# A transformer layer on one core: inverse norms by way of DRAM for four more units, step 0 weighed in three passes, another order of the last feed-forward steps

## The edit

Weighing and buffers: step 0 lists its tiles with the 128-column one first, and its columns from 128 on are split and weighed in three passes; `prob_hi` and `prob_lo` get two buffers in turn; `wo_hi` and `wo_lo` keep one, and are written at another place. Norms: only the first two units are spread by TensorE, the other four take the way over DRAM, and their `normalise` stands in head 0; key units are written raw to `k_norm` and multiplied in place. In the final layer norms the variance goes to GpSimd before the negated mean is computed. In the experts' end both last `up` stand ahead of the two `down`, and both halves' `down_ahead` ahead of the first `turn_result`.

```diff
-    ((0, 0, 0, 512), (0, 3, 512, 128), (0, 1, 640, 384)),
+    ((0, 0, 512, 512), (0, 3, 0, 128), (0, 1, 128, 384)),
...
-PARTED = {1: 0, 3: 0, 4: 128}
+PARTED = {0: 128, 1: 0, 3: 0, 4: 128}
...
+SPREAD = 2
...
-        wo_hi, wo_lo = sb("wo_hi", [P, 2, G, D], F32R), sb("wo_lo", [P, 2, G, D], F32R)
+        wo_hi, wo_lo = sb("wo_hi", [P, G, D], F32R), sb("wo_lo", [P, G, D], F32R)
...
-        prob_hi, prob_lo = sb("prob_hi", [P, 1024], F32R), sb("prob_lo", [P, 1024], F32R)
+        prob_hi, prob_lo = sb("prob_hi", [P, 2, 1024], F32R), sb("prob_lo", [P, 2, 1024], F32R)
...
         def raw_of(t):
+            if UNITS[t] < 0:
+                return k_norm[:, UNITS[t] + KVH, :]
             return raws[FRONT_PAIR[t] if t < len(FRONT) else 0]
...
         def rinv_of(t, b):
-            if t < len(FRONT):
+            if t < SPREAD:
                 return late_ps if b else early_ps
             return rinv_all[:, b * QB:(b + 1) * QB]
...
-            for j in range(2, H):
-                g, hg = divmod(j - 2, G)
-                if j == 2:
+            for t in range(SPREAD, len(UNITS)):
+                if UNITS[t] == -KVH + 1:
                     load_wq(1)
-                    load_wo(1)
...
-                elif hg == 0 and g + 1 < KVH:
+                elif g >= 0 and hg == 1 and g + 1 < KVH:
                     load_wo(g + 1)
...
-                if m >= 1:
-                    user = next(u for u in range(n) if parted(u) == m - 1 and is_parted(u))
+                if m >= 2:
+                    user = next(u for u in range(n) if parted(u) == m - 2 and is_parted(u))
                     act.wait_ge(weighted.sem, weighted.at(user))
...
-                if g + 1 < KVH and hg == 2 and i == 3:
-                    wo_hi_part(g + 1)
+                if g >= 1 and hg == 0 and i == 4:
+                    wo_hi_part(g)
...
-            norm_both(-3)
-            front_variance(5)
-            norm_both(-2)
             if is_parted(0):
                 prob_lo_part(0)
-            norm_both(-1)
+            front_variance(5)
...
                 if i == 0:
+                    if h == 0:
+                        norm_both(-3)
...
                     if n == 1:
                         wo_lo_part(0)
-                    if g + 1 < KVH and hg == 1:
+                        norm_both(-2)
+                    if g >= 1 and hg == 1:
+                        wo_lo_part(g)
+                    if g + 1 < KVH and hg == 2:
                         k_lo(g + 1, 1)
...
                     add(n, 1)
+                    if h == 0:
+                        norm_both(-1)
...
-                    if g + 1 < KVH and hg == 3:
-                        wo_lo_part(g + 1)
...
-                nc.vector.tensor_scalar(minus_mean[:, k, tiles], mean_var[:, k, tiles, 0], -1.0, None, ALU.mult)
                 nc.vector.tensor_scalar(var_eps[:, k, tiles], mean_var[:, k, tiles, 1], LN_EPS, None,
                                         ALU.add).then_inc(norm_var.sem, 1)
+                nc.vector.tensor_scalar(minus_mean[:, k, tiles], mean_var[:, k, tiles, 0], -1.0, None,
+                                        ALU.mult).then_inc(norm_minus.sem, 1)
...
             project_front(-3, 7)
-            front_spread(2)
...
             score(0)
-            front_spread(3)
...
             score(1)
-            front_spread(4)
             score(2)
...
-                if n == 0:
-                    front_spread(5)
...
             for step in range(LAST, NSTEPS):
                 up(0, step)
-                down(0, step - 2)
+            for step in range(LAST - 2, NSTEPS - 2):
+                down(0, step)
...
             down_last(0)
-            down_ahead(0, 1)
+            for d in range(DC):
+                down_ahead(d, 1)
             turn_result(0)
-            down_ahead(1, 1)
             down_last(1)
```

More of the change, by code:

```diff
@@ L41 @@
 STEP_WIDTH = (1024, 1024, 512, 1024, 1024)
-STEP_MASKS = (((0, 1, 128), (512, 2, 128)), (), ((0, 2, 256),), (), ((0, 2, 128), (512, 1, 128)))
+STEP_MASKS = (((0, 2, 128), (512, 1, 128)), (), ((0, 2, 256),), (), ((0, 2, 128), (512, 1, 128)))
 STEP_ADDS = (
-    ((0, (0, 128), 0, "copy"), (0, (128, 512), 128, 640), (0, (384, 512), 512, None)),
+    ((0, (0, 128), 512, "copy"), (0, (128, 512), 640, 128), (0, (384, 512), 0, None)),
     ((1, (0, 512), 0, 512),),
@@ L236, in layer @@
         wkv = [capped[:, n, :].rearrange("p (c k) -> p c k", c=DC) for n in range(2)]
-        wkv_hi = [w.rearrange("p (c k) -> p c k", c=DC) for w in (oT_hi[:, 0, :], prob_hi[:])]
-        wkv_lo = [w.rearrange("p (c k) -> p c k", c=DC) for w in (oT_lo[:, 0, :], prob_lo[:])]
+        wkv_hi = [w.rearrange("p (c k) -> p c k", c=DC) for w in (oT_hi[:, 0, :], prob_hi[:, 0, :])]
+        wkv_lo = [w.rearrange("p (c k) -> p c k", c=DC) for w in (oT_lo[:, 0, :], prob_lo[:, 0, :])]
         xT = prob_sum
@@ L255, in raw_of, with raw_before @@
         def raw_of(t):
+            if UNITS[t] < 0:
+                return k_norm[:, UNITS[t] + KVH, :]
             return raws[FRONT_PAIR[t] if t < len(FRONT) else 0]
+        def raw_before(t):
+            return t - 1 if t > len(FRONT) else None
         def before(t):
@@ L388, in layer @@
         norm_var = signal("norm_var", NB)
+        norm_minus = signal("norm_minus", NB)
         norm_rstd = signal("norm_rstd", NB)
@@ L447, in load_wo @@
                 sp.dma_start(wo_raw[:], dram["wo"][g]).then_inc(wo_in.sem, 16)
-            for j in range(2, H):
-                g, hg = divmod(j - 2, G)
-                if j == 2:
+            for t in range(SPREAD, len(UNITS)):
+                if UNITS[t] == -KVH + 1:
                     load_wq(1)
-                    load_wo(1)
-                elif hg == 2 and g + 2 < KVH:
+                g, hg = divmod(UNITS[t] - 2, G)
+                if g >= 0 and hg == 2 and g + 2 < KVH:
                     load_wq(g + 2)
-                elif hg == 0 and g + 1 < KVH:
+                elif g >= 0 and hg == 1 and g + 1 < KVH:
                     load_wo(g + 1)
-                u, t = j - 2, nth(j)
+                u = t - SPREAD
                 sp.wait_ge(q_rinv_done.sem, q_rinv_done.at(t))
@@ L516, in inverse_root @@
                 pool.wait_ge(q_var_done.sem, q_var_done.at(t))
-                if 1 <= t <= len(FRONT):
+                if 1 <= t <= SPREAD:
                     pool.wait_ge(q_spread.sem, q_spread.at(NB * (t - 1) + NB - 1))
-                elif t > len(FRONT):
-                    pool.wait_ge(rinv_out.sem, rinv_out.at(t - 1 - len(FRONT)))
+                elif t > SPREAD:
+                    pool.wait_ge(rinv_out.sem, rinv_out.at(t - 1 - SPREAD))
                 nc.gpsimd.tensor_tensor(q_rinv[:], q_var[:], minus_half[:], ALU.pow).then_inc(q_rinv_done.sem, 1)
@@ L567, in _ @@
                     pool.wait_ge(norm_rstd.sem, norm_rstd.value(k, b))
+                    pool.wait_ge(norm_minus.sem, norm_minus.value(k, b))
                     nc.gpsimd.tensor_tensor(norm_shift[:, k, tiles], minus_mean[:, k, tiles], rstd[:, k, tiles],
@@ L580, in leave_unit @@
                 square, whole = square_of(t)[:, cols], src
-                if t >= len(FRONT):
+                if t >= SPREAD:
                     square = square.rearrange("p (i c) -> p c i", i=HALF)
@@ L585, in leave_unit @@
                 nc.scalar.activation(square, whole, ACT.Square).then_inc(q_squared.sem, 1)
-                if before(t) is not None:
-                    act.wait_ge(q_normed.sem, q_normed.at(NB * before(t) + b))
+                if raw_before(t) is not None:
+                    act.wait_ge(q_normed.sem, q_normed.at(NB * raw_before(t) + b))
                 gamma = gammas[:, 1:2] if j < 0 else gammas[:, 0:1]
@@ L643, in wo_hi_part @@
                 act.wait_ge(wo_in.sem, wo_in.at(g))
-                if g >= 2:
-                    act.wait_ge(out_projected.sem, out_projected.at(4 * G * (g - 1) - 1))
-                nc.scalar.activation(wo_hi[:, g % 2], wo_raw[:], ACT.Copy).then_inc(wo_hi_done.sem, 1)
+                if g >= 1:
+                    act.wait_ge(out_projected.sem, out_projected.at(4 * G * g - 1))
+                nc.scalar.activation(wo_hi[:], wo_raw[:], ACT.Copy).then_inc(wo_hi_done.sem, 1)
             def tanh(n):
@@ L651, in tanh @@
                 if n == 2:
-                    act.wait_ge(q_normed.sem, q_normed.at(NB * 4 + 1))
+                    act.wait_ge(q_normed.sem, q_normed.at(NB * nth(1) + 1))
                 if n >= 3:
@@ L669, in exp @@
                 if n == 2:
-                    act.wait_ge(q_normed.sem, q_normed.at(NB * 3 + 1))
+                    act.wait_ge(q_normed.sem, q_normed.at(NB * nth(0) + 1))
                 if n >= 3:
@@ L683, in prob_hi_part @@
                 act.wait_ge(exp_done.sem, exp_done.at(n))
-                if m >= 1:
-                    user = next(u for u in range(n) if parted(u) == m - 1 and is_parted(u))
+                if m >= 2:
```

(21 more changed lines are left out.)

## The computation

```python
q = _rmsnorm(q, q_gamma)
k = _rmsnorm(k, k_gamma)
attn = jnp.einsum('bhtd,bhsd->bhts', q, k) * SCALE
attn = CAP * jnp.tanh(attn / CAP)
attn = jnp.where(causal, -jnp.inf, attn)
attn = jax.nn.softmax(attn, axis=-1)
out = jnp.einsum('bhts,bhsd->bhtd', attn, v)
...
x = _layernorm(x + out @ wo.T)
...
def _expert_apply(xf, w1, b1, w2, b2):
    return jnp.maximum(xf @ w1 + b1, 0.0) @ w2 + b2
# 2 shared experts, averaged; 32 routed ones, each weighed by its gate (top 6 of 32)
x = _layernorm(x + shared_out + routed_out)
```

## Baseline

| | |
|---|---|
| median of 3 runs | 659.67 us |
| the profiled execution's own time | 660.38 us |
| its span | 658.5 us |
| PE busy | 642.3 us (98%) |
| DVE (VectorE) busy | 499.0 us (76%) |
| ACT (ScalarE) busy | 409.5 us (62%) |
| POOL (GpSimd) busy | 83.8 us (13%) |
| chain that ended last | PE 88%, DVE 7%, issue 2%, ACT 2%, POOL 1% |

### Its profile

How to read it: one execution, slowest core, us unless ns; L and a number is a source line. 1 busy time by engine, 2 the same in 40 slices (tenths; PEclk the granted TensorE clock), 3 DMA queues, 4 the chain that set the end, 5 groups by cost and what they waited for, 6 DMA issues and landing times.

```text
span 658.5 us, 10189 instructions
## 1 busy us (share of the span) xinstructions
PE 642.3 (98%) x3230; PEld 528.7 (80%) x3230; DVE 499.0 (76%) x971; ACT 409.5 (62%) x511; POOL 83.8 (13%) x118
## 2 busy tenths in 40 slices
PE   8999999999999999999999999999999999999994
PEld 5887788888888888888887667888888888888873
DVE  3565898889988999889889986766666666666665
ACT  6578978789787988879776554333333333333333
POOL 1232022220222112220220300000000000000001
PEclk9999999999999999999999999999999999999999
DMA  6000121101210101101120100111111111111101
GB/s 255 33 1 32 33 65 35 30 35 34 65 33 1 65 34 34 32 2 33 33 84 1 33 0 25 48 48 48 48 48 48 48 48 48 48 48 48 48 25 64
DMA packets 23941, 28.60 MB, mean 43 GB/s; under 512 B 6240, under 2 KB 20704, under 8 KB 23904
## 3 DMA queue, kind: packets, MB, share of 16 engines
q1 hardware_dynamic: 23344, 27.75, 13.7%
q10 hardware_dynamic: 560, 0.39, 0.2%
HBM read 27.03 MB, written 1.11 MB: 43 GB/s over the span
## 4 chain that ended last, share of the span: by engine, by line
PE 88%; DVE 7%; issue 2%; ACT 2%; POOL 1%; DVEq 0%; POOLq 0%; ACTq 0%
PE psum_attn L1365 63%; PE psum_attn L1641 19%; PE psum_attn L1411 4%; DVE res L1031 1%; DVE prob_sum L987 1%; PE psum_attn L1429 1%; ACT prob_hi L688 1%; DVE key_sum L1011 1%; DVE stats L1195 1%; POOL rstd L564 1%; DVE prob_lo L901 1%; PE psum_attn L1361 1%; ACT k_norm L789 0%; DVE wq_lo L901 0%; PE psum_attn L1621 0%
## 5 line engine op out<-in xcount | busy, mean ns | idle before, releaser
L836 ACT ACTIVATE capped<-psum_attn,b 128x1024 f32<-128x1024 f32 x44 | 49.1, 1117 | 150.6 <-PE psum_attn L1365 150.6
L1233 DVE TENSOR_TENSOR qT_lo<-prob,qT_hi 128x1024 fp32r<-128x1024 f32 x43 | 52.7, 1225 | 78.0 <-ACT qT_hi L845 78.0
L1365 PE MATMUL psum_attn<-x_hi,wq_hi 128*128 128x512 f32 x244 | 100.3, 411 | 1.4 <-DVE res L1031 0.7
L1365 PE MATMUL psum_attn<-x_lo,wq_hi 128*128 128x512 f32 x244 | 95.5, 392 | 0.0
L1365 PE MATMUL psum_attn<-x_hi,wq_lo 128*128 128x512 f32 x244 | 95.3, 391 | 0.0
L656 ACT ACTIVATE capped<-psum_attn 128x1024 f32<-128x1024 f32 (+1 forms) x80 | 74.6, 933 | 9.9 <-PE psum_attn L1365 9.8
L678 ACT ACTIVATE prob<-capped 128x1024 f32<-128x1024 f32 (+1 forms) x80 | 77.6, 970 | 2.0 <-DVE prob_sum L996 2.0
L1641 PE MATMUL psum_attn<-qT_hi,wq_hi 128*128 128x512 f32 x184 | 73.2, 398 | 2.1 <-DVE qT_lo L1345 0.8
L1641 PE MATMUL psum_attn<-qT_lo,wq_hi 128*128 128x512 f32 x184 | 72.7, 395 | 0.0
L1641 PE MATMUL psum_attn<-qT_hi,wq_lo 128*128 128x512 f32 x184 | 72.5, 394 | 0.0
L1365 PE MATMUL psum_attn<-qT_hi,kT_hi 128*128 128x512 f32 (+1 forms) x192 | 68.5, 357 | 0.4 <-ACT capped L656 0.4
(11 more groups left out here) (169 smaller groups left out, 1326.7 us busy)
## 6 DMA issues: line engine op xcount, KB each, us to landing
wq_raw<-in_w SPq DMA_DIRECT2D x92, 128.0 KB, 2.0
rinv_all<-rinv SPq DMA_DIRECT2D x14, 512.0 KB, 4.0
wq_raw<-in_wq SPq DMA_DIRECT2D x4, 512.0 KB, 4.3
wo_raw<-in_wo SPq DMA_DIRECT2D x4, 512.0 KB, 3.3
prob_sum<-in_xT SPq DMA_DIRECT2D x2, 512.0 KB, 4.5
res<-in_x SPq DMA_DIRECT2D x1, 1024.0 KB, 10.1
capped<-in_wkv SPq DMA_DIRECT2D x1, 512.0 KB, 6.7
out_x<-v_all SPq DMA_DIRECT2D x1, 512.0 KB, 3.0
```

What stands on the lines that cost most here:

```text
L836: nc.scalar.activation(hidden[:, s, :], slot[s], ACT.Relu, bias=bias).then_inc(relu_done.sem, 1)
L1233: nc.vector.tensor_tensor(h_lo[:, s, :], gated[:, s, :], f32(h_hi[:, s, :]), ALU.subtract).then_inc(h_split.sem, 1)
L1365: mm = nc.tensor.matmul(out, stationary, moving, start=first and j == 0, stop=final and j == len(passes) - 1, skip_group_check=True)
```

## A guess before measuring

TensorE was taken to bound the kernel, busy 20.44 of 20.50 us in the heads. Terms -4.0 - 3.4 + 1.0 + 2.0 + 1.2 = -3.2 us gave 656.5; the forecast was 656.0 us, range 652.5 to 659.5.

## On the chip

Change in run time: +0.34%.

The changed kernel takes 662.51 us (median of 8 runs, 661.52 to 663.19) against 660.38 us for the kernel before (8 runs, 659.47 to 660.71). The ratio is 1.0034, 95% interval 1.0025 to 1.0043: slower by 0.3%, about 2.1 us. Its profiled execution takes 663.0 us with a span of 661.2 us; the before's span is 658.5 us, so the two traces have to account for 2.7 us.

The account below looks back on a forecast made before the run.

Parts of the forecast that it names:

- Step 0 in three passes saves 0.27 us a head, 4.0 us in all: Step 0 of 15 heads: weighing falls from 1.72 to 1.45 us on TensorE, saving 0.27 us a head, 4.0 in all.
- The front gains 3.4 us and gives 1 us back: Front: four units lose TensorE spreads, saving 3.4 us; weigh(0) waiting for a rounded copy and subtraction returns about 1 us.
- VectorE at 96% costs TensorE 2 us of waits: Heads: one more 1.09 us subtraction a head makes VectorE 96% busy; 2 us of new TensorE waits allowed.
- The tail loses 1.2 us: Experts' end: down(42) behind up(45) delays step 44's w2 split; with the norm's shorter chain, 1.2 us slower.
- The strongest way to the other side: VectorE becomes the bound, 664 us: Heads: VectorE becomes the bound, each of 15 loses 0.6 us; with the tail, 664 us. Chance of slower: 0.13.

## Looking back

### Why the prediction was wrong

It forecast 656.0 us (652.5 to 659.5), faster; the change made the kernel slower by 0.34%, to 662.51 us. The main cause is one instruction's place in VectorE's queue. The subtraction that step 0's three passes need was put ahead of the residual that frees the PSUM bank of TensorE's next projection. At this projection TensorE waited for the residual in twelve heads, 4.1 us in all as recorded, where it had waited in three, 0.7 us; and a late start costs more than the recorded wait (0.47 us where 0.19 is shown). With the subtraction moved behind that residual, and nothing else altered, the kernel took 654.97 us, and the heads (from step 2 of head 0 to the first product of the experts) 315.62 us instead of 322.36: 6.7 us less for the same work. Before, they took 319.71. So without this one place the change would have been faster, as forecast.

- *Step 0 in three passes saves 0.27 us a head, 4.0 us in all.* Right for a head: 1.45 us for what had taken 1.72 (read from step 4, which had the same widths). With the subtraction well placed, 13 heads took 266.33 us with the three passes and 269.80 with whole float32 in step 0, 0.27 us a head. Short for the sum: in the last heads, where no projection covers the wait for the split, the passes lost 1.0 us, so they won 2.5. A whole float32 product goes over its columns four times where a split one goes three times: the section "TensorE Precision Notes" of the Trainium skill's page "FP8 and Floating Point Precision" states four passes for true FP32. The trace agrees roughly: at 0.23 us for a pass over 512 columns, four passes over 1,024 would take 1.84 us and three 1.38, and 1.72 was measured.
- *The front gains 3.4 us and gives 1 us back.* Right for the gain: with step 0 in whole float32 and the rest of the change, the front from the first split product to step 2 of head 0 took 43.93 us against 47.34 before, 3.4 us less. Roughly right for the price: with the three passes it took 45.16, and 44.55 to 44.75 in three more traces with the same instructions there, so 0.6 to 1.2 us came back. But the wait was another one than forecast. The rounded copy and the subtraction did not come last; weighing waited 1.21 us (0.70 to 0.75 in the other three traces) for the sum of the last key unit's squares, which VectorE now does behind that subtraction, and whose PSUM bank the first weighing writes. That is the same mistake of order, once, in small. A further wait of 0.41 us, for ScalarE's tanh, is there without the three passes too.
- *VectorE at 96% costs TensorE 2 us of waits.* This is the step that failed. The heads lost 2.65 us where this step and the saving together should have won 2.0. Against the kernel with step 0 in whole float32, whose heads took 318.09 us, the three passes should have brought 4.0 us and cost 4.3: the waits cost about 8.3 us, not 2.0, and 6.7 of them came back when the subtraction was moved. The forecast priced the new operation by the engine's load. Load was hardly the price: with VectorE 95% busy over four heads and the subtraction elsewhere, TensorE lost 0.3 us of 82. The price was a lateness of about 1 us for all that stands behind the new operation until the next idle stretch, and the first thing behind it was one that TensorE had almost no slack for (in an ordinary head of the kernel before, the residual ended at 217.00 and the projection started at 217.26, on time; in three heads it was already late). The timeline of VectorE before showed this: residual, reciprocal, residual at the end of step 4. The code said where the subtraction would go: its line stood between the reciprocal and the second residual in the kernel before too, without effect there, so the diff does not show it.
- *The tail loses 1.2 us.* Right in kind, and too small in size: 1.84 us by the traces, and with the old order alone put back the experts took 277.67 us against 279.45, and 277.61 before. The chain was the forecast one: down(42), moved behind up(45), released late the buffer that the split of w2 for step 44 needs (3.09 us of waiting), and gate, rounding and remainder of step 44 and the last gates followed it. Short in the forecast: it took the remainder of step 44 to start near 641.9; it started at 643.15. Of these 1.25 us the experts' later begin has 0.86; most of the other 0.4 is that up(45), moved forward, waited 0.55 us for the split of its own weights, which held down(42) and all that follows it.
- *The strongest way to the other side: VectorE becomes the bound, 664 us.* The time came out near, for another reason: no head was bound by VectorE's work, and the same work in another order took 654.97 us. Nor do its own terms give 664: 659.67 us, 15 heads at 0.6, the front's gain of 2.4 and the tail's 1.2 make about 667.5.

The sum of what was measured: start +0.4, front -2.2, heads +2.65, tail +1.8, together +2.7 us between the two traces.

### What to carry to other kernels

When an operation is added to an in-order queue, do not ask only whether the engine has room for it. List what stands behind it until that engine next idles, and for each item who waits and how much slack that one has: an engine 95% busy cost TensorE 0.3 us over four heads here, and the same work one place earlier cost 6.7 us over all of them. Then place the new operation by the time at which its own result is needed: even in the later place the subtraction ended 1.1 us before its reader started. Before pulling a product ahead to fill a hole, ask what the product that it displaces releases: down(42) was worth little as work and much as the release of a buffer.

### What the runs showed of the hardware

With the subtraction behind the residual, VectorE was almost 98% busy over two heads (40.31 of 41.32 us), and TensorE took only 0.30 us longer for the same 242 matmuls than over two heads with VectorE 92% busy (41.32 against 41.02 us). The Trainium skill's page "Perfetto Trace Analysis", section "Tensor Engine Instruction (MATMUL, LD_WEIGHTS)", calls VectorE's queue a strict FIFO. The trace agrees: the residual started at 174.06, right behind the 1.05 us subtraction, although the product it reads had been issued before 171.2.

A wait of TensorE costs more than the view shows. At a projection with 0.19 us of recorded wait, the first matmul started 0.36 us late and the next followed after 0.34 us instead of 0.23, so 0.47 us were lost. Some holes show no wait at all, since matmul records overlap: a matmul that started 0.42 us behind the one before it, where the pitch is 0.23, had none in its record (its weight load had one, of 0.45 us). Such losses are found from start to start.

The front's first products did not end at the same time: the first split product began between 12.98 and 14.24 us in six traces, five of them of kernels with the same front, so a difference of that size between two single traces is better read from landmark to landmark.
